# A transformer stack with eight experts on eight cores: the expert biases as one rounded product of 72 stacked rows, and the last expert group in two halves

**Trace summary.** How to read it: one execution, slowest core, us unless ns; L and a number is a source line. 1 busy time by engine, 2 the same in 40 slices (tenths; PEclk the granted TensorE clock), 3 DMA queues, 4 the chain that set the end, 5 groups by cost and what they waited for, 6 DMA issues and landing times. The chain is left out here.

```text
span 140.3 us, 2678 instructions; the slowest of 8 cores (138.2 to 140.3 us)
## 1 busy us (share of the span) xinstructions
PE 128.9 (92%) x1012; PEld 106.2 (76%) x1012; DVE 84.2 (60%) x280; ACT 61.9 (44%) x141; POOL 44.2 (31%) x64
## 2 busy tenths in 40 slices
PE   6879989999979789999999997999999999999990
PEld 6759966587868666668799997998786668787760
DVE  2637384546225997824759999254287225779653
ACT  4343538587267258855427411693502661130100
POOL 8400740008999000000830002606000998340000
PEclk9999999999999999999999998699999999999999
DMA  4799998700000693000000000000000000000002
GB/s 111 163 369 253 345 342 272 266 12 0 0 0 0 177 327 100 5 0 0 0 5 0 0 0 2 5 0 0 0 0 5 2 0 0 0 5 0 0 0 75
DMA packets 3888, 9.96 MB, mean 71 GB/s; under 512 B 1231, under 2 KB 2212, under 8 KB 3236
## 3 DMA queue, kind: packets, MB, share of 16 engines
q1 hardware_dynamic: 3732, 9.78, 22.2%
q10 hardware_dynamic: 144, 0.02, 0.2%
HBM read 9.53 MB, written 0.26 MB: 70 GB/s over the span
## 5 line engine op out<-in xcount | busy, mean ns | idle before, releaser
L1092 PE MATMUL ring<-busy 128*128 128x256 f32 x178 | 29.8, 310 | 1.1 <-POOL busy L470 1.1
L1092 PEld LDWEIGHTS ring<-busy 128*128 128x128 f32 x178 | 25.1, 206 | 2.6 <-issue 1.2
L646 ACT ACTIVATE probs<-ring 77x512 f32<-77x512 f32 (+1 forms) x32 | 16.9, 594 | 6.5 <-PE ring L1262 6.4
L492 POOL TENSOR_TENSOR rstd<-ve,half_neg 128x1 f32<-128x1 f32 x6 | 3.3, 555 | 35.8 <-DVE ve L778 35.8
L507 POOL TENSOR_TENSOR w_lo<-w,w_hi 128x512 fp32r<-128x512 f32 x8 | 9.9, 1277 | 11.0 <-DVE mpad L902 11.0
L884 DVE TENSOR_REDUCE mxv<-ring 128x2 f32<-128x512 f32 x16 | 10.0, 685 | 3.4 <-PE ring L1227 3.4
L1196 PE MATMUL ring<-q_lo,sel 128*128 128x256 f32 (+1 forms) x48 | 9.7, 300 | 1.3 <-DVE q_lo L858 1.3
L603 ACT ACTIVATE q_hi<-ring,col 128x256 fp32r<-128x256 f32 (+1 forms) x12 | 4.9, 424 | 12.7 <-PE ring L1102 12.4
L858 DVE SCALAR_TENSOR_TENSOR q_lo<-ring,col,q_hi 128x256 fp32r<-128x256 f32 (+1 forms) x12 | 4.8, 418 | 8.8 <-ACT q_hi L603 8.7
L536 POOL TENSOR_TENSOR w_lo<-w,w_hi 128x512 fp32r<-128x512 f32 x8 | 9.9, 1282 | 0.0
L1191 PE MATMUL ring<-q_hi,sel 128*128 128x256 f32 (+1 forms) x48 | 9.4, 292 | 0.2 <-ACT q_hi L603 0.2
(11 more groups left out here) (189 smaller groups left out, 282.4 us busy)
## 6 DMA issues: line engine op xcount, KB each, us to landing
w<-in_weights SPq DMA_DIRECT2D x4, 1024.0 KB, 11.3
w<-in_weights SPq DMA_DIRECT2D x6, 256.0 KB, 8.8
w<-in_weights SPq DMA_DIRECT2D x2, 768.0 KB, 13.8
row<-in_rows SPq DMA_DIRECT2D x1, 1408.0 KB, 10.6
X<-in_x SPq DMA_DIRECT2D x1, 256.0 KB, 3.0
w_raw<-in_w_t SPq DMA_DIRECT2D x1, 256.0 KB
out<-X SPq DMA_DIRECT2D x2, 128.0 KB, 1.8
ctx_raw<-in_ctx SPq DMA_DIRECT2D x1, 77.0 KB
```

The costliest lines, as they stand in the source:

```text
L646: a_.activation(probs[s][0:np_, 2 * (gb % 2) + row_half(s, ph[3]), :], b[0:np_, :], ACT.Exp, scale=QSCALE).then_inc(c.counted("act_read", ...
L1092: mm(b[:, 0:2 * P], busy[:, 0:P], busy[:, :], start=True, stop=True)
```

**Old kernel.**

- median of 3 runs: 142.13 us (142.1 to 142.25)
- profiled execution, its own time: 142.29 us
- its span on the slowest core: 140.3 us
- spans of cores 0, 1, 2, 5, 7 (granted TensorE clock 0.988): 140.0 to 140.3 us
- spans of cores 3, 4, 6 (granted TensorE clock 1.0): 138.2 to 138.7 us
- TensorE busy (matmuls): 128.9 us, 92%
- VectorE busy: 84.2 us, 60%
- GpSimd idle before its first `rstd`, ended by VectorE: 0.78 us

**Reference program.**

```python
router_logits = jnp.einsum('bsd,ed->bse', x, W_router) + b_router
router_weights = jax.nn.softmax(router_logits, axis=-1)
...
router_weights = sparse.at[b_idx, s_idx, topk_idx].set(topk_w)   # the two largest of 8, the others 0
expert_out = jnp.einsum('bsd,eod->bseo', x, W_experts) + b_experts
return jnp.einsum('bseo,bse->bso', expert_out, router_weights)
```

**Patch.** One rounded product of stacked rows, and two halves.

The weights of a token are written three times into a row of 72: in columns 0 to 7 the rest that rounding leaves, in columns 32 to 39 and 64 to 71 the rounded part. The bias rows are stacked to match: rounded, rounded, rest. One product of the two stacks in rounded FP32 (`F32R`) on 72 rows takes the place of the FP32 product on 8. VectorE makes the stack of weights (`w_stack`) between the sums of group 0 and of group 1, and the stack of biases (`b_split`) in the third attention; GpSimd zeroes three more buffers at the start, and the biases are loaded by three DMAs in place of one. The last group of stream 1 is made in two halves of 256 columns, the second in the stream's `obank` once the bias has been read from it. VectorE takes both experts of stream 0 ahead of those of stream 1 in this group.

```diff
@@ -47,6 +47,8 @@
...
+BIAS_STEP = 32
+BIAS_ROWS = 2 * BIAS_STEP + NE
@@ -125,7 +127,7 @@
...
-        scores += [("negmax", a, 1)] + ex(0, 0, 1) + [("mt", a, 1)] + ex(1, 0, 1) + pv(0, 0, 1)
+        scores += [("negmax", a, 1)] + ex(0, 0, 1) + [("mt", a, 1)] + ([("b_split",)] if a == 2 else []) + ex(1, 0, 1) + pv(0, 0, 1)
@@ -149,7 +151,7 @@
     + layernorm(4) + [("z_fp8",), ("ffn8",)]
     + layernorm(5) + [("z_t", 5)]
     + attention_phases(2)
-    + layernorm(6) + [("z_t", 6), ("x_copy",), ("router",), ("route",), ("expert", 0), ("expert", 1), ("w_t",), ("expert", 2),
+    + layernorm(6) + [("z_t", 6), ("x_copy",), ("router",), ("route",), ("expert", 0), ("w_stack",), ("expert", 1), ("w_t",), ("expert", 2),
                       ("b_experts",), ("expert", 3), ("store",)]
 )
 
@@ -295,7 +297,8 @@
...
-        b_ex = sb("b_ex", [NE, D])
+        b_rows = sb("b_rows", [BIAS_ROWS, D])
+        b_hl = sb("b_hl", [BIAS_ROWS, D], F32R)
@@ -334,7 +337,8 @@
...
-        wt = both("wt", [NE, P])
+        w_stack = both("w_stack", [P, BIAS_ROWS], F32R)
+        wt = both("wt", [BIAS_ROWS, P], F32R)
@@ -447,8 +453,11 @@
...
-                             (rb[:, :], router_b.partition_broadcast(P)), (b_ex[:, :], b_experts)):
+                             (rb[:, :], router_b.partition_broadcast(P))):
...
+            eng.wait_ge(preset, N_PRESET)
+            for i in range(3):
+                eng.dma_start(b_rows[i * BIAS_STEP:i * BIAS_STEP + NE, :], b_experts).then_inc(b_in, 16)
@@ -458,6 +467,8 @@
             for s in STREAMS:
...
+                if s == 1:
+                    eng.wait_ge(last_summed, 1)
                 eng.dma_start(out[tile(s), :], X[:, s, :]).then_inc(c.counted("stored", s, 16), 16)
             for s in STREAMS:
@@ -480,6 +491,9 @@
...
+            g.memset(b_rows[:, :], 0.0).then_inc(preset, 1)
+            for t in STREAMS:
+                g.memset(w_stack[t][:, :].bitcast(F32), 0.0).then_inc(preset, 1)
@@ -730,7 +744,7 @@
                 elif name == "w_t":
                     for s in STREAMS:
                         eng.wait_ge(sems["wt_full"][s], 1)
-                        a_.activation(wt[s][:, :], obank[s][0:NE, 0:P], ACT.Copy).then_inc(c.counted("wt_copied", s), 1)
+                        a_.activation(wt[s][:, :], obank[s][0:BIAS_ROWS, 0:P], ACT.Copy).then_inc(c.counted("wt_copied", s), 1)
@@ -1042,13 +1056,47 @@
                     for s in STREAMS:
                         eng.wait_ge(*c.own(s))
                         v.scalar_tensor_tensor(e(s, 7), e(s, 6), one_(s, 6), e(s, 1), ALU.mult, ALU.mult).then_inc(c.counted("weights_ready", s), 1)
+                elif name == "b_split":
+
+                    r = slice(2 * BIAS_STEP, 2 * BIAS_STEP + NE)
+                    eng.wait_ge(b_in, 48)
+                    v.tensor_copy(b_hl[:, :], b_rows[:, :]).then_inc(b_split, 1)
+                    eng.wait_ge(b_split, 1)
+                    v.tensor_tensor(b_hl[r, :], b_rows[r, :], b_hl[r, :].bitcast(F32), ALU.subtract).then_inc(b_split, 1)
+                elif name == "w_stack":
+
+                    for s in STREAMS:
+                        both_hi = w_stack[s][:, BIAS_STEP:].rearrange("p (g r) -> p g r", r=NE)[:, 0:1 + BIAS_STEP // NE:BIAS_STEP // NE, :]
+                        v.tensor_copy(both_hi, scr[s][:, 7, :].unsqueeze(1).to_broadcast([P, 2, NE])).then_inc(c.counted("dve_step", s), 1)
+                    for s in STREAMS:
+                        eng.wait_ge(*c.own(s))
+                        v.tensor_tensor(w_stack[s][:, 0:NE], scr[s][:, 7, :], w_stack[s][:, BIAS_STEP:BIAS_STEP + NE].bitcast(F32), ALU.subtract).then_inc(
+                            c.counted("stack_ready", s), 1)
                 elif name == "b_experts":
                     for s in STREAMS:
                         eng.wait_ge(sems["bias_full"][s], 1)
                         eng.wait_ge(*c.own(s))
                         if c.unread(s, ("oproj", 2)):
                             eng.wait_ge(*c.reader(s, ("oproj", 2)))
-                        v.tensor_tensor(X[:, s, :], obank[s][:, 0:D], X[:, s, :], ALU.add).then_inc(c.counted("dve_step", s), 1)
+                        v.tensor_tensor(X[:, s, :], obank[s][:, 0:D], X[:, s, :], ALU.add).then_inc(c.counted("bias_read", s), 1)
+                elif ph == ("expert", 3):
+
+                    for s in STREAMS:
+                        if c.news("bank_full", s, JOB_OF[ph] + 1):
+                            eng.wait_ge(sems["bank_full"][s], JOB_OF[ph] + 1)
+                        b = bank[s][JOB_OF[ph] % RING]
+                        eng.wait_ge(*c.own(s))
+                        v.scalar_tensor_tensor(X[:, s, :], b[:, 0:D], scr[s][:, 7, 6:7], X[:, s, :], ALU.mult, ALU.add).then_inc(
+                            c.counted("dve_step" if s == 0 else "dve_read", s), 1)
+                        if s == 0:
+                            eng.wait_ge(*c.own(s))
+                            v.scalar_tensor_tensor(X[:, s, :], b[:, D:2 * D], scr[s][:, 7, 7:8], X[:, s, :], ALU.mult, ALU.add).then_inc(
+                                c.counted("dve_read", s), 1)
+                        else:
+
+                            eng.wait_ge(last_half, 1)
+                            eng.wait_ge(*c.own(s))
+                            v.scalar_tensor_tensor(X[:, s, :], obank[s][:, 0:D], scr[s][:, 7, 7:8], X[:, s, :], ALU.mult, ALU.add).then_inc(last_summed, 1)
                 elif name == "expert":
                     for h in range(2):
                         for s in STREAMS:
@@ -1377,6 +1425,18 @@
                         if c.unread(s, ("z_t", 6)):
                             eng.wait_ge(*c.reader(s, ("z_t", 6)))
                         fill(project(b[:, 0:NE], lambda k: feat[:, k, tile(s)], lambda k: wr[:, k, :]), s, ph)
+                elif ph == ("expert", 3):
+                    def product(o, s, a, b):
+                        for k in range(KC):
+                            for i, part in enumerate(weight_parts("ex3", k, a, b)):
+                                mm(o, feat_hi[:, k, tile(s)], part, start=k == i == 0, stop=False)
+                        for k in range(KC):
+                            last = mm(o, feat_lo[:, k, tile(s)], weight_parts("ex3", k, a, b)[0], start=False, stop=k == KC - 1)
+                        return last
+                    fill(product(free(0, ph)[:, :], 0, 0, 2 * D), 0, ph)
+                    fill(product(free(1, ph)[:, 0:D], 1, 0, D), 1, ph)
+                    eng.wait_ge(sems["bias_read"][1], 1)
+                    product(obank[1][:, 0:D], 1, D, 2 * D).then_inc(last_half, 1)
                 elif name == "expert":
                     eng.wait_ge(ex_lo_ready, SPLITS_EX if ph[1] < 2 else SPLITS)
                     for s in STREAMS:
@@ -1393,13 +1453,14 @@
                         fill(last, s, ph)
                 elif name == "w_t":
                     for s in STREAMS:
-                        if c.news("weights_ready", s, 1):
-                            eng.wait_ge(sems["weights_ready"][s], 1)
-                        tr(obank[s][0:NE, 0:P], scr[s][:, 7, :], ident).then_inc(c.counted("wt_full", s), 1)
+                        if c.news("stack_ready", s, 1):
+                            eng.wait_ge(sems["stack_ready"][s], 1)
+                        tr(obank[s][0:BIAS_ROWS, 0:P], w_stack[s][:, :].bitcast(F32), ident).then_inc(c.counted("wt_full", s), 1)
                 elif name == "b_experts":
+                    eng.wait_ge(b_split, 2)
                     for s in STREAMS:
                         eng.wait_ge(sems["wt_copied"][s], 1)
-                        mm(obank[s][:, 0:D], wt[s][:, :], b_ex[:, :], start=True, stop=True).then_inc(c.counted("bias_full", s), 1)
+                        mm(obank[s][:, 0:D], wt[s][:, :], b_hl[:, :], start=True, stop=True).then_inc(c.counted("bias_full", s), 1)
 
 
 # ---- launch: lays the arguments out, one batch element for each core ----
```

More of the change, by code:

```diff
@@ L235 @@
            "fp16_ready", "feat_rounded", "feat_split", "gelu_split", "logits_ready", "expl_ready", "weights_ready",
-           "wt_full", "wt_copied", "bias_full")
+           "stack_ready", "wt_full", "wt_copied", "bias_full", "bias_read")
 class Counter:
@@ L382, in build @@
         x_in = one("x_loaded")
+        b_in, b_split = one("expert_biases_loaded"), one("expert_biases_split")
+        last_half, last_summed = one("last_half_full"), one("last_half_summed")
         ex_hi_ready, ex_lo_ready = one("expert_weights_rounded"), one("expert_weights_split")
@@ L392, in build @@
         setup_done = one("setup_steps")
-        N_LATE = 5
-        PRESET_BUSY, PRESET_MASK, PRESET_TABLE, PRESET_SELECT, PRESET_POWER, PRESET_PADS, N_PRESET = 1, 2, 3, 5, 6, 12, 14
+        N_LATE = 4
+        PRESET_BUSY, PRESET_MASK, PRESET_TABLE, PRESET_SELECT, PRESET_POWER, PRESET_PADS, N_PRESET = 1, 2, 3, 5, 6, 12, 17
         def W(name, k, a, b):
```

**After the run.** The kernel now needs 0.82% less time.

The kernel takes 141.12 us after the change, 142.33 us before (medians of 20 runs each); the ratio is 0.9918, with a 95% interval of 0.9897 to 0.9938. By this ratio the kernel takes 1.17 us less (0.88 to 1.47). The prediction was 141.4 us.

The account below looks back on a forecast made before the run. TensorE was taken to set the last stage's pace, with VectorE becoming the limit after the change. The last sum would end at 137.25 us instead of 138.0 us, net 0.75 us off: 141.4 us, range 140.8 to 142.0.

Parts of the forecast that it names:

- The bias product: On TensorE in the last stage: two full-precision products of 1.06 us become rounded ones of 0.3 us with weight loads, saving 0.75 us.
- The pause: TensorE waits 0.65 us ahead of the transposes, until VectorE has both stacks ready near 130.0 us.
- nearly the whole saving on the bias goes back here: At the transposes, TensorE's wait of 0.65 us takes back nearly all of the 0.75 us saved on the bias.
- VectorE as the limit at the end: From the third group's last product, near 133.3 us, VectorE's sums and bias additions set the end, at 137.25 us.
- forecast net of 0.75 us: End of the last stage: the last sum ends at 137.25 us where it ended at 138.0 us before.
- Halved products are just in time: Last group: the halved products, near 136.6 us, come in time for VectorE's last sums; only one sum must wait.
- Work put into idle time: The memsets, the split of the biases and the extra loads fall into idle time; no cost was put on them.
- The slower way: TensorE's pause at the transposes lowers its granted clock: 1.7 us longer, kernel 143.1 us; chance of any slower result 0.07.

**Why the prediction was right, and where its terms were off.**

**The main cause.** The expert stage is the stretch from the start of the last router pair on VectorE to the end of the last sum on `X`. Two things were taken off the path that sets its end, and one was put on it. From the moment when the third group's last product is full to the last sum, 5.33 us became 3.82 us: the FP32 bias products no longer hold TensorE, and one sum instead of three waits for the last product. In front of that, a pause of 0.41 us was added, as TensorE waits for the stack of weights at the transposes. The stage went from 10.48 to 9.38 us, 1.10 us of the measured 1.17 us (0.88 to 1.47). The stacked bias product alone shortened the stage by 0.62 us, the halves with the new order alone by 0.66 us, both together by 1.10 us.

**Direction and place: right.** The prediction put the gain into the last stage, with a saving on the bias, a pause at the transposes, and VectorE as the limit behind the third group. The runs showed each of the three. The forecast was 141.4 us; 141.12 us were measured, within its range.

**The bias product: the term was too small.** The prediction took 0.75 us, from 1.06 us of FP32 products to an estimated 0.3 us. With the stacked product alone it measured 1.03 us. The products themselves fell by 0.83 us, to 0.23 us. The other 0.2 us lie around the FP32 products. The first of them started 0.55 us behind the start of the pair of products ahead of it, where the first rounded one starts 0.46 us behind; and the first rounded product behind them started 0.34 us ahead of its successor, where such products start 0.23 us apart. The prediction had priced the bias products and not their neighbours. The Trainium skill, "FP8 and Floating Point Precision", section "TensorE Precision Notes", says that true FP32 takes four passes through the array; the trace lies near that rule, as 1.06 us against 0.23 us for the same 256 columns is 4.6 times.

**The pause: too large.** The prediction took 0.65 us. With the stack made ahead of the first sums (one wait on VectorE comes with it), the stage was 0.40 us shorter, which is the pause's price. The prediction's own times gave 0.54 us (stacks ready at 130.0 us, transposes at 129.46 us before), and it put 0.1 us more on top. The stacks were also ready about 0.1 us earlier than it thought. The prediction's "nearly the whole saving on the bias goes back here" fails by this: 0.41 us of 1.03 us go back.

**VectorE as the limit at the end: right, but its steps differed.** In the chain of waits that whole stretch belongs to VectorE. The prediction added up 3.91 us from the third group's last product to the end (three sums 1.27, two bias additions 0.74, four sums 1.9); it took 3.82 us. The sums and the bias additions overlap at their seams: the last four sums start 1.85 us behind the first of the three, not 2.01 us. The last four took 1.97 us, close to 1.9 us but not for the reason given. The prediction let none of them overlap, yet the third, on the other stream, started only 0.40 us behind the second; the second started 0.51 us behind the first, and the fourth 0.58 us behind the third.

**What the errors made of the forecast.** The forecast of the stage was 0.35 us too long (0.75 us less than before, and 1.10 us measured). Of this 0.24 us are the pause and about 0.09 us the end on VectorE; the rest is rounding. The bias term has no part in it, for it does not stand in the sum that gives the end: that its 0.75 us equals the forecast net of 0.75 us is chance. With VectorE as the limit, hardly any of the 0.28 us by which the term was too small could land, as an estimate from two rows: after the change the last group's first product was full at 134.79 us, and VectorE took it up only at 135.05 us. That is also why the two parts, 0.62 and 0.66 us alone, gave 1.10 us and not 1.28 us together: with the bias product short, VectorE reaches the last four sums without a wait, where it still waited 0.73 us with the FP32 product.

**"Halved products are just in time": right.** The last half product was full at about 136.22 us, and VectorE was free for it at about 136.44 us. With the last product whole instead, VectorE waited 0.19 us and the stage was 0.22 us longer.

**Work put into idle time: right, with little room.** GpSimd ended its three new memsets at 4.71 us and then still waited 1.17 us ahead of its first `rstd`. The split of the biases ended on VectorE at 114.06 us, 0.24 us ahead of its next work.

**The slower way: it did not come.** The prediction's way to a slower end was a new fall of TensorE's clock at the pause, which it priced at 1.7 us from the spans of the cores before. On all eight cores the granted clock was 1.00 from 126 us to the last product after the change, pause included. The fall that the slowest core shows lies at 84 to 92 us (a mean of 0.79 there), in the kernel before as in the one after.

**What to carry to other kernels.**

A saving on one engine counts only up to where another engine becomes the limit: two parts worth 0.62 and 0.66 us alone gave 1.10 us here. Look at which operations stand behind the last product, since taking both sums of one stream ahead of those of the other was worth 0.26 us with no work saved. And where a small operation feeds another engine's queue, put it ahead of the bulk work: four small VectorE operations behind four sums instead of ahead of them cost 0.40 us.

**What the hardware showed that was not expected.**

- **Two small VectorE operations beside GpSimd took 1.39 us each.** The rows of VectorE and GpSimd after the change, in the third attention:

```profile
111.25 1.39 DVE L1063 CAST b_hl<-b_rows 72x256 fp32r<-72x256 f32 x1
112.67 1.39 DVE L1065 TENSOR_TENSOR b_hl<-b_rows,b_hl 8x256 fp32r<-8x256 f32 x1
```

```profile
108.73 10.18 POOL L521 TENSOR_TENSOR w_lo<-w,w_hi 128x512 fp32r<-128x512 f32 x8 [10.69 <-DVE mpad L916]
```

  Both have SBUF operands alone and run while GpSimd subtracts tensors in SBUF, a mean of 1.31 us each. Two casts of 128x256 with SBUF operands, at 5.65 us while GpSimd was idle at their start, took 0.43 us together. The Trainium skill, "GPSIMD Engine Reference", section "Key points", says that GpSimd shares its SBUF interfaces with VectorE and that instructions in a 2-port mode or with two SBUF inputs contend; the second operation here has two SBUF inputs and so fits that, the first has one, and no row shows its mode. That GpSimd is the cause is not shown: no run here took its work away.

- **A wait on the operation just before costs VectorE 0.11 us.** Sums of the two streams in turn start 0.40 us apart (135.56 and 135.96 us after the change), a sum that waits for the one before it 0.51 us (135.05 and 135.56 us). The Trainium skill, "VectorE: DVE Perf Modes", section "The DRAIN you can't avoid", says of eight copies in a row that a semaphore after each cost nothing extra. For the sums here the measured 0.11 us decides. A second wait seems to cost another 0.06 us, though what it waits for is long there: the last sum waits for its half product (full at 136.22 us) and for the sum before it, and starts 0.58 us behind that sum; without the wait for the half, with the last product whole, it started 0.52 us behind it (137.31 and 137.83 us).

- **The fall of the clock at 84 to 92 us sets the slowest core in either kernel.** In the profile of before, cores with a mean clock of 0.988 lasted 140.0 to 140.3 us and those at 1.0 138.2 to 138.7 us; after, the cores at 0.985 and 0.987 lasted 138.6 and 139.3 us and the others 137.2 to 137.8 us. The change left this alone; what brings the fall was not tried. Between 84 and 88 us after the change TensorE was busy for 3.20 us of 4 us on core 3, whose clock then fell (0.58 from 88 to 92 us), and for 3.22 us on core 0, whose clock stayed at 1.00.
